# State scan scheduled by halves of the batch, with the work around it interleaved

### What does this kernel compute?

```python
# block 4: state scan
x_proj = x @ proj_in_w.T + proj_in_b
delta = softplus(x_proj @ B_w.T)               # (4, 256, 16)
sigA = sigmoid(A)                              # (256, 16)
h = h * sigA + x_t[:, :, None] * d_t[:, None, :]      # each of 256 steps
y_t = h.sum(axis=1) @ C_w.T + D_param * x_t
x = layernorm(x + (y @ proj_out_w.T + proj_out_b + x))
# block 5: latent attention, keys and values from ctx_2048, queries from x
kv_c = kv @ W_kvc;  k_rope = rope(kv_c @ W_kr)
q_c = x @ W_dq;     q_nope, q_rope = q_c @ W_uq, rope(q_c @ W_qr)
```

### What was edited?

The scan takes all 16 states of the first half, then all 16 of the second. The first half's projection, step sizes and tokens by row come ahead of the scan, and the second half's come between its first units; ScalarE copies the second half's tokens out of PSUM. The PSUM ring of the scan has four banks instead of six, and banks 4 and 5 serve what is interleaved. Key latents, values and the key rotation (multiplied on GpSimd instead of VectorE) stand between the units. So do, under the second half, the first half's sums, output, residual, norm, transposes and query latents. After the last unit the second half's share of this is interleaved with the first three query pairs. The output bias is no longer a matmul of one row: GpSimd adds half of it to x ahead of the doubled residual. The one-hot selector is written by GpSimd instead of loaded, and several buffers are moved.

```diff
@@ -238,14 +241,16 @@
 
         def scan_unit(n):
 
-            q, half, j = n // 8, n // 4 % 2, n % 4
-            return q, half, j
+            return n // 4 % 4, n // 16, n % 4
 
         SCAN_UNITS = 2 * ST
 
         def scale_tokens(eng, n, tiles, scale_op, done):
 
             q, half, j = scan_unit(n)
+            if n % 16 == 0:
+                eng.wait_ge(sem("s_delta"), half + 1)
+                eng.wait_ge(sem("x_p"), 2 * (half + 1))
             if n >= 4:
                 eng.wait_ge(sem("s_uT"), 2 * (n - 3))
             for i in tiles:
...
+            def in_proj(half):
+
                 pe.wait_ge(sem("ln_xT"), 8 + 2 * (half + 1))
-                proj(bank[k][:, :], pinT, c * P, half).then_inc(sem("s_xp"), 1)
-            pe.wait_ge(sem("s_xpT"), 4)
-            for i in range(NT):
                 for c in range(DC):
-                    last = mm(bank[4][:, ST * i:ST * i + ST], xpT[:, c, i * P:(i + 1) * P], wBT[:, c, :],
-                              start=(c == 0), stop=(c == DC - 1))
-            last.then_inc(sem("s_pre"), 1)
-
-            for k in range(4):
-                for i in range(2):
+                    proj(bank[4 * half + c][:, :], pinT, c * P, half).then_inc(sem("s_xp"), 1)
+
+            def step_sizes(half):
+
+                pe.wait_ge(sem("s_xpT"), 2 * (half + 1))
+                o = bank[(2, 7)[half]]
+                for i in range(4):
+                    at = (4 * half + i) * P
                     for c in range(DC):
-                        last = pe.transpose(bank[k][:, (2 * i + c) * P:(2 * i + c + 1) * P],
-                                            xpT[:, c, (2 * k + i) * P:(2 * k + i + 1) * P], ident[:, :])
-                last.then_inc(sem("s_xp_t"), 1)
+                        last = mm(o[:, ST * i:ST * (i + 1)], xpT[:, c, at:at + P], wBT[:, c, :],
+                                  start=(c == 0), stop=(c == DC - 1))
+                last.then_inc(sem("s_pre"), 1)
+
+            def tokens_back(half):
+
+                for w in range(2):
+                    o = bank[((3, 0), (4, 5))[half][w]]
+                    for i in range(2):
+                        at = (4 * half + 2 * w + i) * P
+                        for c in range(DC):
+                            last = pe.transpose(o[:, (2 * i + c) * P:(2 * i + c + 1) * P],
+                                                xpT[:, c, at:at + P], ident[:, :])
+                    last.then_inc(sem("s_xp_t"), 1)
 
...
                     m = 2 * n + c
-                    if m >= 6:
-                        pe.wait_ge(sem("s_scan"), m - 5)
+                    if m >= 4:
+                        pe.wait_ge(sem("s_scan"), m - 3)
                     for i in range(4):
-                        last = pe.transpose(bank[m % 6][:, i * P:(i + 1) * P],
+                        last = pe.transpose(bank[m % 4][:, i * P:(i + 1) * P],
                                             scaled[:, n % 4, i, c * P:(c + 1) * P], ident[:, :])
                     last.then_inc(sem("s_uT"), 1)
 
             def state_sums(G):
 
-                q, half = G // 2, G % 2
+                q, half = G % 4, G // 4
                 pe.wait_ge(sem("s_scan"), 8 * (G + 1))
                 for c in range(DC):
                     for j in range(4):
-                        last = mm(bank[6 + half][32 * j:32 * j + 32, :], onesel[:, q, :], hs[:, half, c, j, :],
+                        last = mm(bank[6 + half][32 * j:32 * j + 32, :], zsel[:, q, :], hs[:, G % 2, c, j, :],
                                   start=(q == 0 and c == 0), stop=(q == 3 and c == 1), skip_group_check=True)
                 last.then_inc(sem("s_z"), 1)
 
-            pe.wait_ge(sem("x_p"), 4)
-            pe.wait_ge(sem("s_soft"), 1)
-            for n in range(SCAN_UNITS + 2):
-                if n < SCAN_UNITS:
-                    transposes3(n)
-                if n % 4 == 1 and n > 4:
-                    state_sums(n // 4 - 1)
-            pe.wait_ge(sem("s_zT"), 2)
-            for k in range(4):
-                c, half = k % 2, k // 2
-                mm(bank[k][:, :], CwP[:, c, :], zT[:, half * HALF:(half + 1) * HALF],
-                   start=True, stop=True).then_inc(sem("s_y"), 1)
+            def outputs(half):
+
+                pe.wait_ge(sem("s_zT"), half + 1)
+                for c in range(DC):
+                    o = bank[(4, 2)[half] + c]
+                    mm(o[:, :], Cw2[:, c, :], zT[:, half, :], start=True, stop=True).then_inc(sem("s_y"), 1)
 
             def out3(i, o):
                 pe.wait_ge(sem("s_yT"), 2 * (i // 4 + 1))
                 for c in range(DC):
-                    mm(o, xpT[:, c, i * P:(i + 1) * P], poutT[:, c, :], start=(c == 0), stop=False)
-                return mm(o, rows[0:1, 264:264 + P], rows[0:1, 8:264], start=False, stop=True)
-
-            close(3, out3)
-
-
-            loaded(pe, "w_kvc", "w_kr", "w_dq")
-            for half in range(2):
+                    last = mm(out3_bank(i), xpT[:, c, i * P:(i + 1) * P], poutT[:, c, :],
+                              start=(c == 0), stop=(c == DC - 1))
+                return last
...
+            def key_ropes(half, r):
+
+                if r:
+                    pe.wait_ge(sem("k_tokT"), 1)
+                else:
+                    pe.wait_ge(sem("k_latT"), 4)
                 if half:
-                    pe.wait_ge(sem("k_tokT"), 1)
-                for r in range(2):
-                    mm(bank[KROPE[2 * half + r]][:, :], w_kr[:, r, :],
-                       keys_b[0:KVC, half * HALF:(half + 1) * HALF], start=True, stop=True
-                       ).then_inc(sem("k_rope"), 1)
-            ln_transposes(3, 1)
-            pe.wait_ge(sem("k_mul"), 4)
-            for half in range(2):
+                    pe.wait_ge(sem("kr_out"), r + 1)
+                mm(bank[5 - r][:, :], w_kr[:, r, :], keys_b[0:KVC, half * HALF:(half + 1) * HALF],
+                   start=True, stop=True).then_inc(sem("k_rope"), 1)
+
...
+            in_proj(0)
+            step_sizes(0)
+            pe.wait_ge(sem("s_xpT"), 2)
+            tokens_back(0)
+            ln_transposes(2, 1)
+            in_proj(1)
+            pe.wait_ge(sem("s_soft"), 1)
+            pe.wait_ge(sem("x_p"), 2)
+            for n in range(SCAN_UNITS):
+                transposes3(n)
+                if n % 4 == 1 and n > 4:
+                    if n == 5:
+                        pe.wait_ge(sem("zsel"), 1)
+                    state_sums(n // 4 - 1)
+                if n == 1:
+                    step_sizes(1)
+                    tokens_back(1)
+                if n == 3:
+                    loaded(pe, "w_kvc", "w_kr", "w_dq")
+                    pe.wait_ge(sem("x_p"), 4)
+                    key_latents(0)
+                if n == 4:
+                    key_latents(1)
+                if n == 6:
+                    latents_by_token()
+                if n == 7:
+                    key_ropes(0, 0)
+                if n == 8:
+                    key_ropes(0, 1)
+                if n == 14:
+                    key_ropes(1, 0)
+                if n == 15:
+                    key_ropes(1, 1)
+                if n == 18:
+                    pe.wait_ge(sem("kr_out"), 4)
+                    outputs(0)
+                if n == 20:
+                    final(3, (0, 1), out3)
+                if n == 22:
+                    final(3, (2, 3), out3)
+                if n == 26:
+                    ln_transposes(3, 0)
+                if n == 28:
+                    query_latents(0)
+            state_sums(7)
             pe.wait_ge(sem("q_split"), 3)
-            pe.wait_ge(sem("operand_lo"), QC_AT + 2)
-            pe.wait_ge(sem("k_add"), 4)
-            pe.wait_ge(sem("k_tokT"), 1)
+            pe.wait_ge(sem("operand_lo"), QC_AT + 1)
...
+            query_pair(0)
+            outputs(1)
+            query_pair(1)
+            pe.wait_ge(sem("q_mul"), 1)
+            final(3, range(4, NT), out3)
+            query_pair(2)
+            pe.wait_ge(sem("q_lat"), 3)
+            ln_transposes(3, 1)
+            query_latents(1)
+            pe.wait_ge(sem("q_mul"), 3)
+            pe.wait_ge(sem("k_add"), 4)
+            pe.wait_ge(sem("k_tokT"), 1)
             attention("a4_", scores4, apply4, False, (0, 1), next_queries)
             pe.wait_ge(sem("a4_oT"), B * NPAIR)
...
+            def merge(half):
+
+                for c in range(DC):
+                    dve.wait_ge(sem("s_y"), 2 * half + c + 1)
+                    x = xpT[:, c, half * HALF:(half + 1) * HALF]
+                    y = bank[(4, 2)[half] + c][:, :]
+                    stt(x, x, vecs[:, 2, c:c + 1], y, ALU.mult, ALU.add).then_inc(sem("s_yT"), 1)
+
+            def residual3(i):
+
+                dve.wait_ge(sem("x_bias"), i + 1)
+                residual(3, i, 2.0, out3_bank)
+
+            def query_low(half):
+
                 hh = slice(half * HALF, (half + 1) * HALF)
-                dve.wait_ge(sem("s_y"), k + 1)
```

(262 more changed lines are left out.)

95 lines of the change are left out of this document (49 added, 46 removed).

### What does the profiler show before the change?

How to read it: one execution, slowest core, us unless ns; L and a number is a source line. 1 busy time by engine, 2 the same in 40 slices (tenths; PEclk the granted TensorE clock), 3 DMA queues, 4 the chain that set the end, 5 groups by cost and what they waited for, 6 DMA issues and landing times.

```text
span 784.8 us, 12244 instructions
## 1 busy us (share of the span) xinstructions
PE 711.3 (91%) x4570; PEld 540.7 (69%) x4570; DVE 493.8 (63%) x937; ACT 301.3 (38%) x704; POOL 302.0 (38%) x431
## 2 busy tenths in 40 slices
PE   6999799999998777699799999999969999999994
PEld 5766564776575544345687777777857888888883
DVE  4489573330153899845798888884365566565656
ACT  3656433012313543102567777774123222222220
POOL 4323216200104543000566666762152454454531
PEclk9999999997999799889999999999987999999998
DMA  7000024010002000000000000001101112112001
GB/s 257 1 3 2 2 90 179 1 34 1 1 1 76 1 1 0 1 0 18 1 2 1 1 1 1 2 1 57 46 20 41 41 42 61 41 41 61 1 1 54
DMA packets 10460, 23.21 MB, mean 30 GB/s; under 512 B 2081, under 2 KB 5218, under 8 KB 10018
## 3 DMA queue, kind: packets, MB, share of 16 engines
q1 hardware_dynamic: 10402, 22.44, 8.6%
HBM read 21.38 MB, written 1.05 MB: 29 GB/s over the span
## 4 chain that ended last, share of the span: by engine, by line
PE 74%; DVE 19%; ACT 3%; issue 2%; DMA 1%; POOL 0%; POOLq 0%; DVEq 0%; SPq 0%; ACTq 0%
PE psum L382 29%; DVE A L1177 9%; PE psum L415 8%; PE psum L848 6%; PE psum L869 4%; PE psum L634 4%; PE psum L857 3%; PE psum L438 3%; PE psum L717 2%; PE psum L489 2%; PE psum L531 1%; DVE probs L1023 1%; DVE A L1090 1%; PE psum L395 1%; PE psum L495 1%
## 5 line engine op out<-in xcount | busy, mean ns | idle before, releaser
L382 PE MATMUL psum<-parts 128*128 128x256 f32 (+2 forms) x1440 | 254.1, 335 | 14.0 <-DVE parts L1044 7.0
L382 PEld LDWEIGHTS psum<-parts 128*128 128x128 f32 (+1 forms) x1440 | 220.6, 193 | 44.5 <-issue 8.6
L1326 ACT ACTIVATE probs<-probs,neg_max 128x256 f32<-128x256 f32 x128 | 64.0, 503 | 44.1 <-DVE neg_max L1027 44.1
L1558 POOL TENSOR_SCALAR probs<-probs,row_rec 128x256 f32<-128x256 f32 x128 | 60.6, 486 | 49.5 <-DVE row_rec L1034 49.1
L1508 ACT ACTIVATE A<-psum 128x512 f32<-128x512 f32 x44 | 26.3, 598 | 129.4 <-PE psum L382 129.4
L1177 DVE TENSOR_TENSOR_SCAN A<-decay,psum 128x256 f32<-128x256 f32 x128 | 74.2, 662 | 2.5 <-PE psum L753 2.5
L1273 DVE TENSOR_TENSOR A<-A,psum 128x512 f32<-128x512 f32 x44 | 30.3, 688 | 70.0 <-PE psum L382 70.0
L848 PE MATMUL psum<-C,A 128*128 128x256 f32 x256 | 70.1, 398 | 2.2 <-DVE probs L1023 2.2
L1637 POOL CAST parts<-C 128x512 fp32r<-128x512 f32 (+1 forms) x44 | 31.1, 706 | 101.6 <-PE psum L382 91.4
L1638 POOL TENSOR_TENSOR parts<-C,parts 128x512 fp32r<-128x512 f32 (+1 forms) x44 | 54.9, 1248 | 3.5
L1546 POOL TENSOR_SCALAR veps<-meanvar 128x4 f32<-128x4 f32 x12 | 2.4, 201 | 139.8 <-DVE meanvar L966 118.2
(11 more groups left out here) (199 smaller groups left out, 1197.7 us busy)
## 6 DMA issues: line engine op xcount, KB each, us to landing
C<-in_experts SPq DMA_DIRECT2D x22, 384.0 KB, 3.1
A<-in_w_o SPq DMA_DIRECT2D x1, 2048.0 KB, 12.3
x_tok<-in_x_tok SPq DMA_DIRECT2D x1, 1024.0 KB, 7.1
ctxT<-in_ctxT SPq DMA_DIRECT2D x1, 1024.0 KB, 10.5
out<-x_tok SPq DMA_DIRECT2D x8, 128.0 KB, 1.8
A<-in_w_uqT SPq DMA_DIRECT2D x1, 768.0 KB, 5.6
xT<-in_xT SPq DMA_DIRECT2D x2, 256.0 KB, 3.8
C<-in_wqk SPq DMA_DIRECT2D x1, 512.0 KB, 4.1
```

Source lines behind the costliest of these rows:

```text
L382: ins = mm(o, left[l], right[r], start=first and n == 0, stop=last and n == 2, skip_group_check=True)
L1326: last = af(slot, scores, ACT.Exp, bias=neg_max[:, u % RING[n], j:j + 1], accum_out=row_sum[:, u % RING[n], j:j + 1])
L1558: last = pool.tensor_scalar(pr, pr, row_rec[:, u % RING[n], j:j + 1], 1.0, ALU.mult, ALU.mult)
```

### How fast was the old version?

| what | value |
|---|---|
| time, median of 3 runs | 785.13 us (782.64 to 785.32) |
| the profiled execution's own time | 786.54 us |
| its span | 784.8 us |
| busy, share of the span | PE 91%, DVE 63%, ACT 38%, POOL 38% |
| 243 to 324 us | PE busy 62.09 of 81.00, DVE 69.58, ACT 31.85, POOL 36.11, granted clock 0.85 |
| 331.5 to 342 us | PE 9.78 of 10.50, DVE 2.24, granted clock 0.56 |
| 342 to 357 us | PE 14.86 of 15.00, DVE 9.58, granted clock 1.00 |
| 357 to 390 us | PE 26.91 of 33.00, DVE 21.75, granted clock 0.98 |

### What did the forecast say?

The prediction took VectorE to bound the kernel during the scan, with a serial tail after it. Sum: 785.1 - 4 (start) - 25 (tail) + 8.5 (VectorE's added work) + 4 (stalls) = 768.6 us; predicted 768.5, range 760 to 777.

### What happened to the run time?

Run time went down by 2.7%.

The changed kernel takes 762.4 us (761.9 to 763.71, 4 runs) against 784.21 us beside it: a ratio of 0.9726, 95% interval 0.9702 to 0.975, or 21.8 us less. The profiled execution has a span of 761.9 us. Ratios and their intervals leave out one execution, of a variant, that took 835.11 us at a mean granted clock of 0.827, where its others had 0.96 to 0.97.

What follows compares the result with a forecast made beforehand.

Steps and rivals of the forecast that it cites:

- Tail: From the last scan to the next attention's first masked score: about 25 us stay of 50.6, so 25 us saved.
- The two output products of the second half: After the last scan: estimated at 3 us, half of 6.12.
- The half of the query latents: After the last scan: one half stays there, estimated at 2 us, half of 3.67.
- The four output tiles: After the last scan: the four output tiles that stay there, estimated at 5 us.
- VectorE's added work under the scan: Under the scan: two merges, four residuals with statistics, four normalises and one low part give back 8.5 us.
- A residual with its statistics: On VectorE under the scan: about 1.1 us a tile, 0.42 us being the first of three operations.
- Stalls of the scan: Near the scan's start: PSUM ring cut from six banks to four, PE and ACT work between units; 4 us given back.
- The start of the scan: Ahead of the scan: softplus starts near 248 instead of 251.2, two copies of tokens less; 4 us gained.
- The way to a loss: In the scan: PE's inserted 23 us of matmuls stop it for nearly all their length, giving 788 us; chance of slower 0.04.

### Why the forecast of a shorter time came out, and what it sized wrongly

The change made the kernel 21.8 us faster (ratio 0.9726, 0.9702 to 0.975); the forecast was 16.6 us faster, 768.5 us, with a range of 760 to 777 that held the 762.4. The mechanism was the forecast's: a serial tail goes under a scan that VectorE limits. The size was 5 us short, most of it in the start of the scan and in a stretch that the sum left out.

**The main cause is the tail behind the last scan.** From the end of the last scan to the first masked score of the next attention it fell from 50.6 to 24.7 us, because key latents, key rotation and the first half's output, norm and query latents run under the scan, and the bias matmuls are gone. The price is a longer scan, 85.4 instead of 74.3 us. With both the keys and the first half's output put back behind the scan, and all else as changed, the kernel came to a ratio of 0.9867, the tail to 42.1 us and the scan to 77.2 us. So about half of the gain (11 of 21.8 us) is what the two save by lying under the scan, net of the longer scan; the two stages of the traces give 9.2 us, and the profile of that run has 2.9 us more ahead of its first scan, which are the clock's (last section). That run still had 8.5 us less in its tail than the kernel before. Of these, 4.6 are the bias matmuls, which alone gave that much when removed from the kernel before. Another 1.4 are the clock: the output product's eight matmuls took 6.07 us in the kernel before without its bias matmuls and 4.71 here, where the granted clock rose from 0.50 to 1.00 after 2.1 us of them instead of 4.8. The rest was not isolated.

**Tail, forecast 25 us, measured 24.7.** The total held by errors that cancel, and its own terms sum to 25.6. The two output products of the second half were put at 3 us, half of a row that had run at a granted clock of 0.60; they ran at 1.00 and took 1.72. The half of the query latents was put at 2 us, half of a row at 1.00; it ran at 0.50 and took 3.73. The four output tiles were put at 5 us and took 3.68. The first score matmuls, 1.72 us on the chain, had no term of their own.

**VectorE's added work under the scan, forecast 8.5 us, measured 7.3.** With that work put back behind the scan, and the same 3.4 us of waits inside, the scan was 7.3 us shorter. A residual with its statistics took 1.0 us instead of the 1.1 assumed.

**Stalls of the scan, forecast 4 us, measured 3.4.** They were put down to work between the first units and a ring of four PSUM banks instead of six. The work is needed for them: with the second half's preparation moved ahead of the scan, and four banks as in the changed kernel, 1.2 us of waits were left inside. The keys matter less: put back behind the scan, they left 2.8 us. What six banks would have done beside the same work stays open. In the changed kernel the waits stand where ScalarE goes through the second softplus, 257.0 to 260.5 us, and where TensorE makes the key latents by token, 267.9 to 271.4 us.

**The start of the scan, forecast 4 us earlier, measured 6.7.** This is the term that was sized worst. The forecast let the softplus begin 3 us earlier and took 1 us more off what follows it; counted from the last normalise of block 3 the softplus began 11.0 us behind it before and 5.9 after, so 5.1 us earlier, and the first scan came another 1.6 us sooner behind that. In the kernel before TensorE's 32 small matmuls for all step sizes waited for both halves' projection and began 7.3 us behind the normalise, at 247.45 us; in the changed kernel the first 16 need one half only and began 1.6 us behind it, at 243.09. Then VectorE, which has to multiply the step sizes in, first copied all four pairs of token tiles, 251.7 to 254.5 us, in the kernel before; it copies two now, done by 246.9. ScalarE still puts the copies of the second half's transposes, 246.4 to 247.5 us, ahead of the softplus, though the step sizes' matmuls had ended at 245.05; no run has them the other way round. What the interleaving of the second half is worth was shown directly: with its projection, step sizes and token copies all done ahead, the first scan began 10.9 us later, the scan was 2.6 us shorter, and the kernel took 770.4 us, ratio 0.9836, 9 us more.

**A stretch that the sum did not hold.** From the first masked score to the end the profiles show 402.7 us before and 400.0 after. The change has no work there, and in six other kernels whose work there is the same it was 400.1 to 401.4 us, also in one that changed nothing but the output bias of the kernel before (400.1). So the change is not its cause, and it most likely belongs to that one execution of the kernel before. For 1.5 us the trace has a place: from 388.6 to 391.9 us the granted clock was 0.50 in the profile of before, and the ninth masked score came 17.3 us behind the first, against 15.8 in the changed kernel, at 1.00 there.

**The bias.** The forecast counted it only inside its term for the tiles. Alone, on the kernel before, its removal made the tail 4.6 us shorter and the kernel 0.9% faster (ratio 0.991, 0.9881 to 0.994). Put back into the changed kernel it made the tail 2.2 us longer, since only four of the eight tiles are still there; the total, 2.7 us more, is within the width of the two intervals.

**What the pieces are worth.** Here my expectations missed most. The keys alone back behind the scan cost 15 us, the first half's output alone 8, both together 11. Keys and output fill each other's waits: beside a tail that already holds the first half's output, the keys run while the second half's statistics are made, and lengthen it by 4.2 us only. In these 4.2, 2.7 us are given back by the clock: the query latents behind the keys took 3.69 us at a granted clock of 1.00, without the keys 6.38 at 0.57. Alone the keys stand in front of the second half's query pairs and output and lengthen the tail by 15.2 us. Their place differs too, between the two: no run has the keys alone behind the output tiles, so how much of the difference is their place and how much their company stays open.

**The way to a loss** that was named, a scan stopped for its whole length by TensorE's inserted work, did not come (it would have given 788 us): after 272 us the scan never waited for its input.

### What carries over to other kernels?

When a stage bound by one engine is followed by a serial tail, split the data so that one part's tail runs under the other part's stage, and charge to that stage only what the bounding engine itself has to do: here the two pieces made the scan 8.2 us longer and the tail 17.4 us shorter. The worth of one moved piece depends on where the others are, so measure it by undoing pieces together as well as singly. A small matmul per tile, such as a rank-one bias, costs nearly its full time where TensorE sets the pace of the tiles (4.6 of 5.0 us for eight, 2.2 of 2.5 for four) and nothing where another engine does.

### What did the runs show of the hardware that was not expected?

TensorE's clock halves at places that matter here, and not always at the same ones. In the changed kernel the windows (bounds, length, busy us of each engine, granted clock, DMA share, GB/s) show it right behind the last scan and again in the query latents and first scores:

```profile
core 0: us, PE busy (x) PEld busy (x) DVE busy (x) ACT busy (x) POOL busy (x), PEclk, DMA share, GB/s
337.20:340.90 3.70, 3.66 (x17) 0.68 (x17) 1.12 (x4) 0.00 (x0) 0.00 (x0) 0.50 0.00 0
353.00:361.90 8.90, 7.41 (x17) 4.43 (x18) 3.02 (x8) 2.88 (x4) 0.55 (x1) 0.50 0.00 0
```

0.50 is 1.2 GHz of the 2.4 GHz. Ahead of the first of these TensorE had waited 4.6 us for the last scans, ahead of the second it had waited for the second half's norm. The Trainium skill, "TensorE: Matmul & The Clock Gate", in its part on the clock gate, names the same two levels; the trace agrees, with 0.50 and 1.00.

The same eight matmuls of the second half's projection took 3.70 us in the changed kernel and 6.03 us in the kernel with only the first half's output put back, though the two programs are the same up to there. Timeline of that kernel:

```profile
247.54 6.03 PE L427 MATMUL psum<-xT,probsT 128*128 128x512 f32 x8 [0.69 <-ACT xT L1393]
...
254.05 2.42 DVE L1251 TENSOR_TENSOR_SCAN A<-decay,psum 128x256 f32<-128x256 f32 x4 [4.33 <-PE psum L774]
```

The granted clock was 0.50 from 247 to 250 us there, and 1.00 in the changed kernel. In two more variants, the one with both pieces put back and the one with the bias matmul put back, these matmuls took 5.50 and 5.90 us. TensorE transposes the first unit only behind that projection, so the first scan began 13.2 us after the normalise instead of 10.3. Three of the five variants of the changed kernel had this in their profiles, so a part of what the experiments show on top of their edits, up to 2.9 us, is this and not the edit.

Splitting the softplus in two costs table loads: the changed kernel has three of 1.28 us each around the scan's start where the kernel before had one. The Trainium skill, "ScalarE: Activation LUTs", section "What ACT_TABLE_LOAD costs", has about 1283 ns for the load, and the trace agrees; it adds a drain of about 1380 ns to every switch, and here the next activation began 1.29 to 1.30 us after each of these loads had begun, and the one ahead ended within 0.02 us of its start, so this trace shows no such drain.
